# First routing of a mixture-of-experts stack: turned logits first, slot norms on ScalarE, filler matmuls in waits, stage places redrawn

## The diff under test

The first group's path is reordered. ScalarE squares and sums the slot rows and scales snT; the factor sqrt(128) goes into g12. In all groups the turned logits (at) come before the logits (ra), the weights over tokens are divided in two halves with a semaphore step each, and for group 0 the row maxima stand after them and the weights and slots go into banks idle then (pair, mix, at). The context is loaded before x, and group 1's input between the expert weights. `keep_clock` multiplies the identity by itself with no reader, in the start and in the last attend and last feed. ORDER and STEPS_AT have new places throughout.

```diff
-ORDER = [("first", 0), ("first", 1), ("first", 2), ("first", 3), ("first", 4), ("second", 0, 0), ("second", 0, 1), ("second", 0, 2),
-         ("second", 0, 3), ("first", 5), ("first", 6), ("first", 7), ("first", 8), ("second", 1, 0), ("second", 1, 1), ("second", 1, 2),
+ORDER = [("first", 0), ("first", 1), ("first", 2), ("first", 3), ("first", 4), ("first", 5), ("first", 6), ("second", 0, 0),
+         ("second", 0, 1), ("second", 0, 2), ("second", 0, 3), ("first", 7), ("first", 8), ("second", 1, 0), ("second", 1, 1), ("second", 1, 2),
          ("second", 1, 3), ("first", 9), ("first", 10), ("first", 11), ("first", 12), ("second", 2, 0), ("second", 2, 1), ("second", 2, 2),
          ("second", 2, 3), ("first", 13), ("first", 14), ("first", 15), ("second", 3, 0), ("second", 3, 1), ("second", 3, 2), ("second", 3, 3)]
...
 STEPS_AT = {
-    "pe": {"attend": (0, 2, 4, 5, 9, 13, 20, 21, 22, 26, 27, 27, 29, 31, 32), "feed": (3, 5, 19), "turn": (2,),
-           "route": (4, 11, 11, 19, 19, 27, 28, 28), "later_consts": (9, 17), "first_route": (8, 8, 15, 17, 17, 27, 28, 30),
-           "first_consts": (4, 10, 10), "last_attend": (0, 1, 1, 5, 6, 6, 6, 21, 21, 28, 28, 28, 28, 32, 32),
-           "last_feed": (13, 27, 32)},
-    "dve": {"attend": (0, 0, 1, 7, 7, 7, 8, 9, 9, 9, 18, 18, 18, 27, 27, 31, 32), "feed": (0, 5, 12), "turn": (3,),
-            "route": (3, 5, 6, 6, 7, 17, 17, 17, 17, 19, 19, 29, 29), "later_consts": (9, 17), "split_later": (8, 8),
-            "first_route": (3, 8, 8, 8, 12, 17, 17, 17, 17, 24, 27, 28, 30), "first_consts": (4, 4, 10),
-            "split_first": (20, 26), "last_attend": (0, 0, 0, 0, 0, 0, 0, 0, 0, 1, 15, 20, 24, 24, 25, 25, 25),
-            "last_feed": (11, 11, 31)},
-    "act": {"attend": (1, 2, 6, 13, 15, 19, 21, 21, 23, 24, 24, 27, 32), "feed": (7, 7), "turn": (1,),
-            "route": (1, 12, 13, 21, 21, 23, 23, 26, 28, 28), "later_consts": (9, 17), "split_later": (8, 8),
-            "first_route": (3, 8, 15, 23, 23, 24, 24, 27, 28, 30), "first_consts": (10,), "split_first": (20, 26),
-            "last_attend": (0, 0, 0, 0, 0, 0, 0, 6, 6, 8, 11, 12, 32), "last_feed": (20, 20)},
-    "pool": {"attend": (0, 16, 29), "feed": (0,), "turn": (6, 20), "route": (2, 14), "later_consts": (9, 17),
-             "first_route": (3, 8), "first_consts": (4,), "last_attend": (7, 15, 27), "last_feed": (11,)},
-    "sp": {"feed": (32,), "route": (19,), "first_route": (3,), "last_feed": (4,)},
+    "pe": {"attend": (0, 2, 4, 5, 9, 13, 20, 21, 22, 25, 27, 28, 29, 31, 32), "feed": (4, 5, 17), "turn": (2,),
+           "route": (4, 6, 17, 19, 21, 27, 28, 28), "later_consts": (3, 26), "first_route": (7, 11, 23, 23, 26, 26, 26, 26),
+           "first_consts": (16, 16), "last_attend": (0, 0, 0, 0, 3, 3, 4, 19, 24, 24, 28, 29, 29, 30, 30),
+           "last_feed": (24, 29, 32)},
+    "dve": {"attend": (0, 0, 0, 3, 6, 6, 9, 13, 14, 15, 18, 18, 21, 23, 26, 31, 32), "feed": (0, 1, 16), "turn": (0,),
+            "route": (0, 4, 5, 8, 11, 16, 17, 17, 17, 19, 21, 21, 30, 30), "later_consts": (3, 15), "split_later": (7, 12),
+            "first_route": (0, 0, 0, 0, 1, 15, 15, 15, 15, 15, 15, 20, 32, 32), "first_consts": (0, 0),
+            "split_first": (24, 26), "last_attend": (0, 0, 1, 6, 6, 6, 6, 8, 8, 24, 24, 24, 27, 30, 31, 32, 32),
+            "last_feed": (26, 28, 32)},
+    "act": {"attend": (1, 2, 4, 13, 13, 19, 21, 23, 24, 24, 24, 29, 31), "feed": (4, 4), "turn": (1,),
+            "route": (0, 4, 15, 22, 22, 23, 23, 26, 29, 30), "later_consts": (13, 13), "split_later": (4, 12),
+            "first_route": (0, 1, 12, 12, 21, 24, 24, 24, 27, 27), "first_consts": (0, 1), "split_first": (16, 23),
+            "last_attend": (0, 0, 0, 0, 5, 17, 17, 27, 30, 30, 30, 30, 32), "last_feed": (31, 32)},
+    "pool": {"attend": (9, 26, 26), "feed": (23,), "turn": (2, 22), "route": (11, 22), "later_consts": (5, 29),
+             "first_route": (0, 14), "first_consts": (0,), "last_attend": (5, 14, 14), "last_feed": (11,)},
+    "sp": {"feed": (10,), "route": (28,), "first_route": (22,), "last_feed": (26,)},
...
-        slot_banks = [ra, [hid[0][:, :], hid[1][:, :]]]
...
+        def slot_banks(g, j):
+
+            return [hid[0][:, :], hid[1][:, :]] if j == 1 else ra if before(g) else at
+
+        def weight_banks(g):
+
+            return ra if before(g) else [pair[:, :], mix[:, :]]
...
-            return (hid[0][:, :], hid[1][:, :], pair[:, 0:TOK]) if ended(g) else (at[0], at[1], mix[:, TOK:2 * TOK])
-
-        names = """vecs_in slots_in mats_in w1_hi_ready w1_lo_ready weights0_in weights1_in weights2_in weights3_in cast_in pool_consts dve_consts pool_pre dve_pre pre_pow pre_pow_out
+            return (hid[0][:, :], hid[1][:, :], hid[1][:, 0:TOK]) if ended(g) else (at[0], at[1], mix[:, TOK:2 * TOK])
...
             def load(g):
                 if before(g):
-                    sp.wait_ge(s["x1_ready"], nth(g, 1, 0))
-                sp.dma_start(x_in[:, :, :], group(x_groups, g)).then_inc(s["x_in_ready"], 16)
-                if before(g):
                     sp.wait_ge(s["kv_ready"], nth(g, 1, 0))
                     sp.wait_ge(s["ctxT_up"], nth(g, 1, 0))
                 sp.dma_start(ctx_in[:, :, :], group(ctx_groups, g)).then_inc(s["ctx_in_ready"], 16)
+                if before(g):
+                    sp.wait_ge(s["x1_ready"], nth(g, 1, 0))
+                sp.dma_start(x_in[:, :, :], group(x_groups, g)).then_inc(s["x_in_ready"], 16)
...
+                if p == 1:
+                    load(1)
...
+            def keep_clock(n, bank):
+
+                for _ in range(n):
+                    pe.matmul(bank[:, 0:TOK], ident[:, :], ident[:, :].unsqueeze(1).to_broadcast([128, T, 128]), start=True, stop=True)
+
             pe.wait_ge(s["dve_consts"], 1)
 
             def first_consts():
+                keep_clock(3, hid[0])
                 pe.wait_ge(s["vecs_in"], 16 * VECS)
                 pe.transpose(mix[:, 0:NVEC], vec_rows[0:NVEC, :], ident[0:NVEC, 0:NVEC]).then_inc(s["vecs_up"], 1)
-                yield
-                pe.wait_ge(s["dve_consts"], 2)
+                keep_clock(1, hid[0])
+                yield
+                pe.wait_ge(s["slots_scaled"], 1)
                 transposes(at[1], slot_rows, "slotT_up", 4)
-                yield
-                pe.wait_ge(s["dve_consts"], 3)
+                keep_clock(1, hid[0])
...
                 transposes(ra[0], xn, "xnT_up")
                 yield
                 pe.wait_ge(s["xnT_ready"], nth(g, 1, 1))
-                pe.wait_ge(s["ctxT_ready"], nth(g, 1, 1))
-                for j in range(T):
-                    t = slice(128 * j, 128 * j + 128)
-                    pe.matmul(ra[j], xnT[:, t], snT[:, :], start=True, stop=True).then_inc(s["L_up"], 1)
-                yield
+                if not before(g):
+                    pe.wait_ge(s["snT_ready"], 1)
                 if not isinstance(g, int) or g >= 2:
                     pe.wait_ge(s["Dm1_ready"], nth(g - 2, 1, 1))
                 elif g == 1:
@@ -614,12 +626,19 @@
                     if c % 2:
                         ins.then_inc(s["LT_up"], 1)
                 yield
-                pe.wait_ge(s["DT_ready"], nth(g, 1, 1))
-                for j in range(T):
-                    pe.wait_ge(s["C_ready"], nth(g, T, j + 1))
-                    for c in range(EP):
-                        ins = pe.transpose(ra[j][:, 128 * c:128 * c + 128], DT[:, c, 128 * j:128 * j + 128], ident[:, :])
-                    ins.then_inc(s["D_up"], 1)
+                pe.wait_ge(s["ctxT_ready"], nth(g, 1, 1))
+                for j in range(T):
+                    pe.matmul(ra[j], xnT[:, 128 * j:128 * j + 128], snT[:, :], start=True, stop=True).then_inc(s["L_up"], 1)
+                yield
+                if before(g):
+                    pe.wait_ge(s["C_ready"], nth(g, T, T))
+                for q in range(2):
+                    pe.wait_ge(s["DT_ready"], nth(g, 2, q + 1))
+                    for j in range(T):
+                        for c in range(2 * q, 2 * q + 2):
+                            ins = pe.transpose(weight_banks(g)[j][:, 128 * c:128 * c + 128], DT[:, c, 128 * j:128 * j + 128], ident[:, :])
+                        if q == 1:
+                            ins.then_inc(s["D_up"], 1)
...
+                    if j == 0 and last(g):
+                        keep_clock(2, pair)
...
+                if last(g):
+                    keep_clock(6, pair)
                 pe.wait_ge(s["mean_ready"], nth(g, 1, 1))
...
+                if last(g):
+                    keep_clock(6, pair)
                 pe.wait_ge(s["Dm1_ready"], nth(g, 1, 1))
...
+                if last(g):
+                    keep_clock(6, pair)
                 pe.wait_ge(s["h3_ready"], nth(g, 1, 1))
...
-                act.wait_ge(s["dve_consts"], 3)
+                act.wait_ge(s["slots_in"], 16)
+                for c in range(4):
```

(84 more changed lines are left out.)

## What the kernel has to compute

```python
xn = rmsnorm(x, norm_gamma); sn = rmsnorm(slot_embeds, slot_norm_gamma)
logits = jnp.einsum('bnd,esd->bnes', xn, sn)
dispatch = jax.nn.softmax(logits, axis=1)
combine = jax.nn.softmax(logits.reshape(b, n, e * s), axis=-1)
slots = jnp.einsum('bnd,bnes->besd', xn, dispatch)
h = jax.nn.gelu(jnp.einsum('besd,edh->besh', slots, w1) + b1[None, :, None, :], approximate=False)
eo = jnp.einsum('besh,ehd->besd', h, w2) + b2[None, :, None, :]
out = jnp.einsum('bmd,bnm->bnd', eo.reshape(b, e * s, DIM), combine)
```

## Where the time went without the edit

| what | us |
|---|---|
| median of 3 runs (lowest 479.24, highest 480.11) | 479.9 |
| profiled execution, its time | 477.42 |
| its span on the core | 475.4 |
| TensorE busy | 424.6 (89%) |
| VectorE busy | 354.9 (75%) |
| ScalarE busy | 307.0 (65%) |
| share of TensorE in the chain that ended last | 71% |

### One profiled run, no edit

How to read it: one execution, slowest core, us unless ns; L and a number is a source line. 1 busy time by engine, 2 the same in 40 slices (tenths; PEclk the granted TensorE clock), 3 DMA queues, 4 the chain that set the end, 5 groups by cost and what they waited for, 6 DMA issues and landing times.

```text
span 475.4 us, 12033 instructions
## 1 busy us (share of the span) xinstructions
PE 424.6 (89%) x4778; PEld 354.9 (75%) x4778; DVE 354.9 (75%) x866; ACT 307.0 (65%) x580; POOL 56.6 (12%) x100
## 2 busy tenths in 40 slices
PE   2549989999999999999999999999999999997285
PEld 1229869787988888887988798888988797884174
DVE  5565747897798679877888779877888775747952
ACT  1345485589377938877577947884777847862461
POOL 3002001100220004000310013000500040001002
PEclk9978999999999999999999999999999999998578
DMA  4940000000000000000000000000000000000000
GB/s 117 328 137 12 12 2 1 23 2 1 1 23 14 3 1 11 11 11 0 0 22 11 0 0 11 11 11 0 2 2 13 1 1 1 14 1 1 1 1 22
DMA packets 15361, 10.00 MB, mean 21 GB/s; under 512 B 1078, under 2 KB 13920, under 8 KB 15328
## 3 DMA queue, kind: packets, MB, share of 16 engines
q1 hardware_dynamic: 15328, 9.53, 6.8%
HBM read 8.48 MB, written 1.05 MB: 20 GB/s over the span
## 4 chain that ended last, share of the span: by engine, by line
PE 71%; DVE 14%; ACT 8%; issue 4%; SPq 1%; POOL 1%; DMA 0%; ACTq 0%; DVEq 0%; POOLq 0%
PE pair L583 19%; PE hid L518 6%; PE hid L519 5%; PE hid L520 5%; PE at L685 3%; PE ra L605 3%; PE at L613 3%; PE mix L555 3%; PE mix L723 2%; PE at L768 2%; PE ra L632 2%; PE ra L621 2%; PE at L717 2%; PE mix L780 2%; ACT hT L817 2%
## 5 line engine op out<-in xcount | busy, mean ns | idle before, releaser
L817 ACT ACTIVATE hT<-hid,vecs 128x256 f32<-128x256 f32 x256 | 102.8, 473 | 84.0 <-PE hid L520 82.9
L583 PE MATMUL pair<-w,hT 128*64 128x128 f32 x2048 | 123.3, 275 | 1.3 <-ACT hT L817 1.1
L583 PEld LDWEIGHTS pair<-w,hT 128*64 128x64 f32 x2048 | 111.0, 137 | 16.5 <-issue 11.7
L518 PE MATMUL hid<-slotsT_hi,w_hi 128*128 128x256 f32 x256 | 82.7, 323 | 2.8 <-DVE slotsT_lo L1097 2.3
L519 PE MATMUL hid<-slotsT_lo,w_hi 128*128 128x256 f32 x256 | 72.2, 282 | 0.0
L520 PE MATMUL hid<-slotsT_hi,w_lo 128*128 128x256 f32 x256 | 72.1, 282 | 0.0
L518 PEld LDWEIGHTS hid<-slotsT_hi,w_hi 128*128 128x128 f32 x256 | 48.6, 190 | 14.5 <-issue 12.2
L519 PEld LDWEIGHTS hid<-slotsT_lo,w_hi 128*128 128x128 f32 x256 | 48.8, 191 | 0.3
L520 PEld LDWEIGHTS hid<-slotsT_hi,w_lo 128*128 128x128 f32 x256 | 48.6, 190 | 0.0
L488 POOL TENSOR_TENSOR f_pow<-f_pow_in,power 128x4 f32<-128x4 f32 x8 | 8.1, 1018 | 288.4 <-DVE f_pow_in L1212 288.4
L1032 DVE TENSOR_TENSOR eo<-pair,b_all 128x512 f32<-128x512 f32 x32 | 21.9, 684 | 14.8 <-PE pair L583 14.8
(11 more groups left out here) (212 smaller groups left out, 801.4 us busy)
## 6 DMA issues: line engine op xcount, KB each, us to landing
exps<-in_L_ffn_w SPq DMA_DIRECT2D x4, 512.0 KB, 7.4
w<-in_L_ffn_w SPq DMA_DIRECT2D x4, 512.0 KB, 7.6
x_in<-in_x SPq DMA_DIRECT2D x8, 128.0 KB, 2.2
ctx_in<-in_ctx SPq DMA_DIRECT2D x8, 128.0 KB, 2.0
out<-res SPq DMA_DIRECT2D x8, 128.0 KB, 1.8
KM<-in_L_ffn_fc_q SPq DMA_DIRECT2D x2, 256.0 KB, 4.6
KM<-in_L_ffn_fc_scales SPq DMA_DIRECT2D x2, 256.0 KB, 5.0
Dm<-in_L_ffn_slot_embeds SPq DMA_DIRECT2D x1, 256.0 KB, 3.0
```

Of the source, the lines that this page charges most:

```text
L518: pe.matmul(out, lhsT[0], rhs[0], start=True, stop=False)
L583: ins = pe.matmul(pair[64 * k:64 * k + 64, 128 * b:128 * b + 128], hT[:, p, k, c, 64 * b:64 * b + 64], w2[:, 2 * p + k, c, :], start=(c == ...
L817: ins = act.activation(hT[:, e // 2, e % 2, c, :], hid[half][:, TOK * (c % 2):TOK * (c % 2) + TOK], ACT.Gelu, bias=vecs[:, C_B1 + HC * e + ...
```

## On the chip

Change in run time: -3.4%.

The changed kernel took 463.38 us (median of 4 runs, 462.18 to 464.61) against 479.99 us before: a ratio of 0.9657 with a 95% interval of 0.9628 to 0.9687. I had forecast 470.4 us and a range down to 466.5. The profiled execution took 462.18 us against 477.42, and its span is 460.2 us against 475.4, so 15.2 us are there to be found in the traces.

The account below looks back on a forecast made before the run. Unfilled TensorE waits bound the start, a nearly always busy TensorE the middle, VectorE's attention chain the end. The sum was 479.9 - 8.3 - 0.5 - 0.7 = 470.4 us, 8 times in 10 between 466.5 and 474.5 us.

Parts of the forecast that it names:

- The middle: Equal groups between start and end: same work in other places, counted 0.5 us less, with 3 us doubt either way.
- The bound itself: Middle: TensorE busy 52.96 of 54 us, so new places give at most about 1 us a group.
- The start: Path to the first expert product: 3 + 3.6 + 1.2 + 0.5 = 8.3 us less, experts beginning near 27 us.
- The normalised input xn: Start: scan product ahead of the vectors, context loaded first, so xn follows earlier; about 3 us, an estimate.
- Taking the logits out of the path: Start: turned logits no longer follow the logits, which took 3.63 us; 3.6 us counted in the sum.
- the moved split of the weights' low part: Start: one split, 1.22 us, moves from between the exponentials and their sums to behind them; 1.2 us counted.
- the softmax in halves: Start: the two-half softmax overlaps the transposes, about 0.5 us gained.
- The reversal's worth: Start: gain from turned logits no longer following the logits, counted at 3.6 us.
- The end: Last stretch, led by VectorE's attention chain: fillers in TensorE's wait, feed product behind the attention values; 0.7 us less.
- My fear: End: the six fillers after the temperature may delay the transposes if the clock is low; no size given.
- The opposite case: Middle: new places open waits over 1.2 us in each of 8 groups, 10 us, ending at 481 us; slower: 0.04.

Follow-up runs that it names:

- Two kernels that differ from it only in the start: The changed kernel without the start's five filler products, 464.13 us; and the changed kernel with the first group's logits again ahead of the turned logits, 464.69 us.
- the second trace of the changed kernel: From the changed kernel run once more as it is, with nothing changed; measured 462.78 us, ratio 0.9659 to the kernel before.

## Looking back

### Why the prediction was wrong

The direction was right, the size was not: 470.4 us forecast with a range of 466.5 to 474.5, 463.38 us measured. The failing step is one term of the sum, the gain of the new places in the equal groups, for which 0.5 us stood with 3 us of doubt and which gave 7.0 us.

- **The middle, forecast at 0.5 us in all, gave 7.0 us; this is the miss.** I wrote that TensorE, busy 52.96 of 54 us, leaves at most about 1 us a group to new places, and then counted 0.5 us for all groups, without a reason for that size. The bound itself was about right. An equal group went from 51.94 to 50.88 us, and from the first group's x2 (the write that ends a group's experts) to the last one's the time fell from 354.00 to 348.07 us; the remaining 1.05 us came between the first expert product and the first x2, a stretch that varies by more than that with the clock. With ORDER and all places of the middle put back into the changed kernel, that stretch took 355.05 us again and the kernel 471.78 us. The places and the order of the pieces are thus the cause; the new order of steps inside route, which that kernel kept, does not make the gain by itself. With the order of the pieces alone put back, the stretch took 352.44 us and the kernel 468.44 us, so ORDER, the list of the expert pieces, carries 4.4 us and the places of the steps 2.6 us of the 7.0 us that were lost with both.
- **Only half of it was idle time.** From the first x2 to the last, TensorE's idle time fell from 8.46 to 5.66 us, and its busy time from 345.54 to 342.41 us with the same 4120 instructions. With the old order of the pieces the busy time was 345.21 us again, and with the old places too 345.08 us: the order of the pieces took time out of the busy part, the places took only idle time. The busy share therefore understated the room. Why the same instructions show less busy time is not shown. The profile models the end of a product, so a short wait for a bank can lie under it and count as busy; with the old order of the pieces TensorE was seen to wait 11 times, 2.7 us in all, for a bank of the first expert layer, and 3 times, 1.0 us, with the new one.
- **The start, forecast at 8.3 us, gave 8.46 us, by terms that cancelled; that the sum came out is luck.** The normalised input xn came 4.41 us earlier, where 3 us were counted. Taking the logits out of the path gave 3.85 us with the steps around them, near the 3.6 us counted, though only half of that is the order's doing, as the next point says. The rest of the way to the first expert product, in which the moved split of the weights' low part and the softmax in halves were counted at 1.7 us, became 0.20 us shorter: the second half's exponential waited on ScalarE behind the copy of the weights' high part (14.46 to 15.52 us, when its input was ready at 14.60), and the row maxima on VectorE, 1.28 us, and the exponentials of the combine weights on ScalarE came in front of the copies that the slots need.
- **The reversal's worth depended on the clock.** Before, the two logit products took 3.63 us; the same two took 1.88 us in the changed kernel, and 3.21 instead of 1.99 us is what the turned products took once the start's fillers, the products that nobody reads, were left out. With the logits put first again they held up the turned ones by 1.82 us, and the kernel took 464.69 us, 1.3 to 1.9 us more. So of the 3.5 us that the logits stood before the turned ones, roughly half was the low clock, and this half was gone in the changed kernel in either order: put first again, the logits took 1.98 us. The clock's first record in the trace of before is at 18.84 us, so the low level at 15.49 us is read from these durations and not from a record. The Trainium skill, TensorE: Matmul & The Clock Gate, Wait — 56ns, not 53.3ns?, gives a product's start-to-start time as columns over 1.2 GHz when the clock is low, and as columns over 2.4 GHz and about 2.5 ns more when it is high. The traces agree in the ratio: the instructions of these two products, 512 columns each, started 0.85 us apart in the middle of the row of before and 0.43 us apart in that of the changed kernel. Each is twice what the rule gives for 512 columns.
- **The end, forecast at 0.7 us less, gained nothing that is seen.** It took 44.26 us before, and 44.50 and 46.65 us in two traces of the changed kernel. Two kernels that differ from it only in the start have 46.38 and 46.45 us there, so in three of four traces the end is 2.1 to 2.4 us longer than before. The kernel before has one trace, so a loss is likely but not settled. With the fillers of the end left out it took 47.38 us and the kernel 464.77 us. My fear that they would delay the transposes came true by 0.68 us, and the feed product came 1.11 us later; shorter products behind them paid for that (transposes of 0.87 instead of 1.94 us, a feed product of 2.01 instead of 3.61 us).
- **The opposite case** was that new places open over 1.2 us of waits a group. The waits did move: one of 0.7 us a group, for the emptying of the bank of the first turned attention tile, went, and one of 0.5 us for the exponential ahead of that tile came. The sum fell. With the new steps inside route but the old places and the old order of pieces, that wait was 1.0 us and the stretch from the first x2 to the last took 355.05 us, 1.05 us more than before: with the old places the changed steps cost time.

### What to carry to other kernels

In a loop where TensorE leads, price a new schedule by the loop: take the idle time of one equal iteration as a gain that may come in every iteration, and widen the range by that number times the iterations, in both directions, before adding detailed sums for the parts run once. A share of busy time near 98% does not bound what reordering can give: here half of the gain came out of time that the page counts as busy. Take out one list at a time to see which part works; here the order of the pieces gave more than the places of the steps. When a product leaves the critical path, price it at the clock it will have after the change, not at the one it had.

### What the runs showed of the hardware

The clock's level in the start and the end differs between executions of one kernel. Windows of the changed kernel around the first expert products:

```profile
20.70:26.70 6.00, 3.79 (x8) 1.25 (x8) 3.97 (x6) 3.46 (x5) 0.00 (x0) 0.50 1.12 311
26.70:32.20 5.50, 5.44 (x25) 5.47 (x26) 1.50 (x7) 2.93 (x7) 0.00 (x0) 0.50 0.42 145
```

TensorE was busy for 5.44 of 5.50 us there and still had 0.50 of its clock, that is 1.2 GHz; in the second trace of the same kernel it had 0.69 there, and before the change the first expert products had 0.64 (35.20 to 40.00 us). In the first trace TensorE had been busy for 1.72 of the 4.50 us from 14.00 to 18.50, still with 1.00 granted, before its clock fell. The stretch from the first expert product to the first x2, the same program each time, by the windows view in the first trace of the changed kernel and in the kernel without the end's fillers:

```profile
26.76:67.63 40.87, 40.43 (x439) 35.94 (x441) 24.43 (x63) 24.68 (x52) 2.05 (x3) 0.93 0.08 27
```

```profile
26.73:65.11 38.38, 37.94 (x439) 33.45 (x441) 24.44 (x64) 24.40 (x52) 2.05 (x3) 1.00 0.09 29
```

With a granted clock of 0.93 it took 40.87 us and with 1.00 it took 38.38 us; in the second trace of the changed kernel it was 39.96 us with 0.96. The end took 44.50 and 46.65 us in the two traces of the changed kernel. The equal groups in between agree to 0.04 us in 348. The Trainium skill, TensorE: Matmul & The Clock Gate, What's actually happening, says that the number of slow products varies from run to run of one kernel; the two traces agree, with the 0.50 and 0.69 above. Differences of 1 or 2 us in such ends are not to be read from one trace of each kernel.
